# A two-layer network on one core: the pseudo-inverse in two groups, the head choice with its transfers in another order, and fewer cleared tiles

## Chip, cores and metric

The kernel runs on one core of a Trainium2 chip, in one launch. The time is the device time of the whole launch in microseconds (us); shorter is better. The compared value is the median over several runs.

## What is computed

x is 8 batches (NB) of 512 tokens (T) of 256 values (D). The parts that matter here, in the reference's order:

```
# L0_attn, Nystrom attention of batch 0: 8 heads of 64, 64 landmarks
scale = max(sum(abs(x),-1)) * max(sum(abs(x),-2));  z = x.T / scale
for _ in range(6):
    xz = x @ z
    z = 0.25 * z @ (13*I - xz @ (15*I - xz @ (7*I - xz)))
out = attn1 @ (attn2_inv @ (attn3 @ v)) + conv(v)      # then @ out_w + out_b
...
# L0_cond2: an LSTM over the 512 tokens, hidden size 256
...
# L0_ffn: of 16 heads each batch takes 4, by the mean of its tokens
logits = mean(h, tokens) @ Wr + br      # softmax, top 4, gates = softmax of the chosen
q,k,v = h @ Wq[heads] + bq[heads], ...  # attention of the 4 heads, gated, @ Wo + bo
...
# L1_attn: 16 heads, causal, rotary, 4 memory keys; then an RNN and 16 experts
```

## The kernel before

The launch is a row of stages, and each stage is a block with one program per engine: TensorE (PE), VectorE (DVE), ScalarE (ACT), GpSimd (POOL) and SyncE (SP), which issues nearly all transfers. Between two blocks all engines meet. Within a block each engine works through its list in the order in which the code is written, and semaphores tie the lists together. No scheduler moves anything.

**Pseudo-inverse** (`nystrom_stage`, second block, L283 to L362). The 8 heads lie as 4 pairs (LP), each a 128x128 block-diagonal float32 matrix. One product (`prod`, L297) is 4 matmuls, one for each pair, into one PSUM bank of 512 columns; each float32 matmul shows in the trace as 2 weight loads and 2 matmuls, so a product has 8 passes. An iteration (of PINV = 6) is: product xt with z; DVE copies it to y (L343) and makes r = 7I - y (L344); product y with r; r = 15I - that (L346); product y with r; r = 13I - that (L348); then two products, zt with r and r with zt; DVE makes the new z from the first (L350) and ACT the new zt from the second (L360). DVE waits for its own last instruction after each (`step`). Behind the loop come the product with t1 (made at L338), the attention and convolution sums into `po` (L319, L322), one ACT copy of all four banks (L362), the output product (L326) and the bias (L354).

**Head choice** (`ffn0_stage`, first block). DVE sums the tokens of HT, 16 rows of 512 per partition (L1324). PE makes the logits, DVE and ACT the softmax, the top 4 and the gates `g`. SP writes indices and gates to scratch in DRAM and reads them back: `idx` (one row, for SP's own registers), `gate` (two transfers, in which every element of 4 bytes is a piece of its own), and `idb` (the indices on all 128 partitions). From `idb` and the bias tables `bt` DVE picks the biases of the chosen heads (L1344 to L1352) and multiplies one with the gate (L1355). SP fetches `bt` at the start of this block with 6 transfers of single elements (L1288).

**Attention core** (`attention_core`), used by the chosen heads (name `picked`, rope off) and again by L1_attn (name `att`, rope on). DVE first clears its tiles (L947 to L953); all other engines wait for `cleared`, 6. Then ACT and POOL split the tokens in two float16 halves (L1087, L1132), and for `picked` the weights too (`high_weights` L1378, `low_weights` L1381). SP's `select` (L1368 to L1374) fetches the chosen heads' weights for each batch, 4 heads of 3 matrices:

```python
with sp.Fori(0,NB+2) as it:
    sp.wait_ge(c.w_ready,it)
    for kk in range(K0):
        r=sp.value_load(idx[0:1,bass.ds((it%NB)*K0+kk,1)],min_val=0,max_val=H0-1)
        for q,src in enumerate((Wq,Wk,Wv)): ...   # one transfer of 64 KB into wst
```

**LSTM** (`lstm_stage`). 16 turns of a loop with 32 time steps each, 1,100 us in all; SP does nothing in it but fetch a piece of a weight for a side product in each turn.

## Time and profile before

| | us |
|---|---|
| median of 3 runs | 3860.9 |
| the 3 runs | 3855.8, 3860.9, 3861.0 |
| the profiled execution, its own time | 3858.0 |
| its span in the trace | 3856.0 |
| pseudo-inverse block, first to last instruction | 143.1 to 238.3 |
| LSTM block, first projection to last step | 515.2 to 1614.5 |
| head choice, first transfer to last DVE instruction | 1618.4 to 1660.2 |
| chosen heads' attention, PE's first matmul | 1677.5 |
| causal attention, clearing starts, PE's first matmul | 2140.7, 2150.3 |

PE is busy for 3165 us (82% of the span), DVE 2274 us (59%), ACT 1687 us (44%), POOL 1210 us (31%). Such shares are means over stages that have different limits; a time in the table is a position on the trace's own clock, which starts at 0.

### The profile page before, as it was taken

How to read it: one execution, taken by the hardware profiler on the slowest of the kernel's cores; microseconds unless marked ns; L12 is line 12 of the kernel's file. 1: busy time of each engine (PE TensorE's matmuls, PEld its weight loads, DVE VectorE, ACT ScalarE, POOL GpSimd, SP SyncE). 2: the span in 40 equal slices, each digit the busy share in tenths (PEclk: the TensorE clock that was granted, in tenths of full speed). 3: DMA queues.
4: the chain of work that ended last, by engine and by line, in shares of the span. 5: the costliest groups of instructions: out<-in, count | busy, mean ns of one | idle time of the engine just before them, and what ended most of it. 6: DMA issues, size and time to landing. Idle time of an engine off the chain costs nothing. (4 is left out here: it accounts for less than half of the span.)

```text
span 3856.0 us, 143648 instructions
## 1 busy us (share of the span) xinstructions
PE 3165.3 (82%) x58952; PEld 2406.9 (62%) x58952; DVE 2273.7 (59%) x6737; ACT 1686.7 (44%) x5145; POOL 1210.4 (31%) x1528
## 2 busy tenths in 40 slices
PE   8567668898988889649987699999999979999681
PEld 5445358888888888625532366666666657777561
DVE  4447744444444444448866788988889845555333
ACT  2149523333333333237753456555556534444231
POOL 0022420000000000023320456555556554444442
PEclk9789855555555555579998899999999965555686
DMA  4011010000000000010000100000000010010346
GB/s 131 0 38 52 11 44 25 14 24 15 14 25 14 25 14 14 17 33 23 22 7 2 51 2 3 3 2 3 2 3 2 2 54 30 31 34 31 93 116 175
DMA packets 112967, 115.96 MB, mean 30 GB/s; under 512 B 55040, under 2 KB 96457, under 8 KB 112370
## 3 DMA queue, kind: packets, MB, share of 16 engines
q1 hardware_dynamic: 104674, 87.36, 8.0%
q0 software_dynamic: 7824, 21.46, 1.5%
q8 instruction: 403, 6.60, 0.7%
...
## 5 line engine op out<-in xcount | busy, mean ns | idle before, releaser
L660 PE MATMUL banks<-hp,whp 128*128 128x8 f16 x24576 | 740.8, 168 | 116.8 <-DVE hp L727 116.7
L660 PEld LDWEIGHTS banks<-hp,whp 128*128 128x128 f16 x24576 | 697.2, 104 | 177.5 <-DVE hp L727 168.7
L693 ACT ACTIVATE ig<-banks 128x32 f32<-128x32 f32 x512 | 100.9, 197 | 575.9 <-PE banks L660 575.9
L722 DVE SCALAR_TENSOR_TENSOR carry<-ig 128x16 f32<-128x16 f32 x512 | 91.9, 180 | 423.9 <-ACT ig L693 423.9
L630 POOL COPY HT<-hist 128x128 f32 x64 | 21.2, 407 | 985.0 <-DVE hp L732 985.0
L1069 ACT ACTIVATE att_PH<-att_stp 128x1024 f16<-128x1024 f32 (+3 forms) x258 | 183.2, 710 | 300.5 <-PE att_stp L871 300.5
L1720 PEld LDWEIGHTS rnn_banks<-rnn_hp,rnn_whp 128*128 128x128 f16 x6144 | 251.5, 108 | 100.3 <-ACT rnn_hp L1778 69.1
L1720 PE MATMUL rnn_banks<-rnn_hp,rnn_whp 128*128 128x8 f16 x6144 | 285.0, 171 | 33.8 <-ACT rnn_hp L1778 10.0
L638 PE MATMUL banks<-xs,wxp 128*128 128x64 f16 x3168 | 263.6, 241 | 0.0
L1128 POOL TENSOR_TENSOR att_QK<-att_rot,att_QK 128x512 f16<-128x512 f32 x133 | 184.2, 1385 | 243.9 <-ACT att_QK L1061 243.9
L988 DVE TENSOR_TENSOR att_PL<-att_P,att_PH 128x1024 f16<-128x1024 f32 (+3 forms) x257 | 236.7, 959 | 0.5 <-issue 0.2
L1872 DVE TENSOR_TENSOR rnn_hp<-rnn_hist,rnn_hp 128x16 f16<-128x16 f32 x512 | 100.2, 196 | 205.2 <-ACT rnn_hist L1779 200.1
L815 PE MATMUL att_pj<-att_hT,att_w 128*128 128x512 f16 x804 | 200.0, 385 | 23.0 <-POOL att_hT L1132 20.3
L1119 POOL TENSOR_TENSOR att_ab<-att_ab,att_rope 128x512 f32<-128x512 f32 x134 | 169.8, 1268 | 137.2 <-DVE att_ab L961 134.4
L1778 ACT ACTIVATE rnn_hp<-rnn_banks 128x16 f16<-128x16 f32 x512 | 93.7, 183 | 269.4 <-PE rnn_banks L1720 269.4
L971 DVE TENSOR_REDUCE att_mx<-att_sp 128x2 f32<-128x264 f32 (+3 forms) x263 | 209.6, 818 | 0.9 <-PE att_sp L845 0.9
L638 PEld LDWEIGHTS banks<-xs,wxp 128*128 128x128 f16 x3168 | 194.4, 126 | 0.0
L1123 POOL TENSOR_TENSOR att_rot<-att_ab 128x512 f32<-128x512 f32 x134 | 188.4, 1406 | 15.3 <-POOL att_ab L1119 1.0
L884 PE MATMUL att_acc<-att_V,att_PH 128*128 128x65 f16 (+1 forms) x3584 | 181.6, 193 | 5.1 <-DVE att_PL L991 4.6
L1074 ACT ACTIVATE att_P<-att_stp 128x1024 f32<-128x1024 f32 (+3 forms) x258 | 180.5, 700 | 5.3 <-DVE att_PL L988 5.3
L884 PE MATMUL att_acc<-att_V,att_PL 128*128 128x65 f16 x1792 | 176.2, 192 | 0.0
L727 DVE TENSOR_TENSOR hp<-og,tc 128x16 f16<-128x16 f32 x512 | 89.7, 175 | 144.2 <-ACT tc L699 144.2
...
## 6 DMA issues: line engine op xcount, KB each, us to landing
...
```

Of the source, the lines that this page charges most:

```text
L638: last=nc.tensor.matmul(out, wxp[:,wpart,k,col:col+128], xs[:,st,xpart,k,steps], start=False,stop=False,skip_group_check=True)
L660: last=nc.tensor.matmul(out, whp[:,wpart,k,col:col+128], hp[:,k,hpart], start=False,stop=True,skip_group_check=True)
L815: last=nc.tensor.matmul(pj[:,:],c_.w_of(n)[:,wpart,k,col:col+P],h_of(n)[:,xpart,k,PM:PM+T],start=(i==0),stop=(i==5)); i+=1
L884: last=nc.tensor.matmul(out[:,0:wide],p[:,h,at:at+P],V[:,n%4,tt,part,h,0:wide],start=(tt==0 and a==0 and p is PH and part==0),stop=(tt==(R ...
L971: i=nc.vector.tensor_reduce(out=mx[:,:,qt:qt+1],in_=s_ps[:,:,at:at+w_],axis=X_AX,op=ALU.max); at+=w_
L988: i=nc.vector.tensor_tensor(PL[:,:,at:at+w_],P32[:,t%2,:,0:w_],PH[:,:,at:at+w_],ALU.subtract)
L1069: nc.scalar.activation(PH[:,:,at:at+w_],st_ps[:,:,0:w_],ACT.Exp,scale=DH**-0.5)
L1074: i=nc.scalar.activation(P32[:,t%2,:,0:w_],st_ps[:,:,0:w_],ACT.Exp,scale=DH**-0.5)
L1119: nc.gpsimd.tensor_tensor(ab[:,1],ab[:,1],c_.tab[:,1],ALU.mult).then_inc(turned,1)
L1123: nc.gpsimd.tensor_tensor(rot_of(j),ab[:,0],ab[:,1],ALU.add).then_inc(summed,1)
L1128: nc.gpsimd.tensor_tensor(dst[:,1],rot_of(j),dst[:,0],ALU.subtract).then_inc(lo,1)
L1720: last=nc.tensor.matmul(pre(st,par)[:,u,j], whp[:,wpart,k,u*P:u*P+P], hp[:,k,hpart], start=False,stop=True,skip_group_check=True)
```

## The change

It has four parts.

1. **Pseudo-inverse.** The 4 pairs become two groups of 2. Each group has its own PSUM banks (the second borrows `po`) and semaphores (`made`, `y_made`, `copied`, `product`). Every product and every DVE or ACT instruction of the iteration is written twice, once for each group, 256 columns wide. r = 7I - y is now read from PSUM, beside the copy to y. The making of t1 goes behind the first step of the first iteration, the extra copy of z (L339) goes away, DVE no longer waits for itself, and ACT copies the four banks of `po` one by one.
2. **Head choice.** The 6 bias transfers go to the start of the LSTM's block. ACT sums 5 of the 16 token rows. SP no longer waits for the gates before it reads the indices back; `idb` comes before the two gate transfers; behind these SP asks for the 12 weight pieces of batch 0, still in the choice block, and `select` begins with batch 1.
3. **Clearing, rope off.** Only `mparts` and the column of ones are written.
4. **Clearing, rope on.** Of V only the last row of tiles, of PH and PL only the strips between the written parts.

```diff
+HP=LP//2; HW=HP*P
+def bank(g,i): return (ps[i][:,0:HW],po[:,i,0:HW])[g]
+def half(x,g): return x[:,g*HP:(g+1)*HP].rearrange("p j n -> p (j n)")
...
+    def prod(g,i,l,rr):
+        for j in range(HP): last=nc.tensor.matmul(bank(g,i)[:,j*P:(j+1)*P],l[:,g*HP+j],rr[:,g*HP+j],start=True,stop=True)
+        last.then_inc(product[g],1)
+    for g in range(2):
+        for j in range(HP): i=nc.tensor.transpose(bank(g,0)[:,j*P:(j+1)*P],A2b[:,g*HP+j],ident[:,:])
+        i.then_inc(turned,1)
...
     for it in range(PINV):
-        n=3+5*it
-        pe.wait_ge(dv,n); prod(ps[0],xt,z)
-        pe.wait_ge(dv,n+2); prod(ps[1],y,r)
-        pe.wait_ge(dv,n+3)
-        if it: pe.wait_ge(ac,it)
-        prod(ps[2],y,r)
-        pe.wait_ge(dv,n+4)
-        prod(ps[1],zt,r)
-        prod(ps[2],r,zt)
+        for g in range(2):
+            pe.wait_ge(made[g],1+4*it)
+            if it: pe.wait_ge(copied[g],it)
+            prod(g,0,xt,z)
+        for g in range(2):
+            pe.wait_ge(y_made[g],it+1); pe.wait_ge(made[g],4*it+2)
+            prod(g,1,y,r)
+        for g in range(2):
+            pe.wait_ge(made[g],4*it+3)
+            prod(g,2,y,r)
+        for g in range(2):
+            pe.wait_ge(made[g],4*it+4)
+            prod(g,1,zt,r)
+            prod(g,2,r,zt)
...
-    i.then_inc(st,1)
-    pe.wait_ge(ac,1+PINV)
+        i.then_inc(values_out,1)
     for q in range(2):
-        for j in range(LP): i=nc.tensor.matmul(ps[q][:,:],out_w[:,j,q*P:(q+1)*P],o[:,j],start=(j==0),stop=(j==LP-1))
-    i.then_inc(st,1)
+        for j in range(LP):
+            if q==0: pe.wait_ge(o_copied,j+1)
+            i=nc.tensor.matmul(ps[1+q][:,:],out_w[:,j,q*P:(q+1)*P],o[:,j],start=(j==0),stop=(j==LP-1))
+        i.then_inc(projected,1)
...
+    for g in range(2):
+        dve.wait_ge(turned,g+1)
+        nc.vector.tensor_copy(half(xt,g),bank(g,0))
+        nc.vector.tensor_scalar(half(z,g),bank(g,0),rs[:,0:1],None,ALU.mult)
+        nc.vector.tensor_scalar(half(zt,g),half(A2b,g),rs[:,0:1],None,ALU.mult).then_inc(made[g],1)
     for it in range(PINV):
-        s=2+5*it
-        dve.wait_ge(st,s+1)
-        step(nc.vector.tensor_copy(f(y),ps[0][:,:]))
-        step(nc.vector.scalar_tensor_tensor(out=r[:,:,:],in0=idl,scalar=7.0,in1=y[:,:,:],op0=ALU.mult,op1=ALU.subtract))
-        dve.wait_ge(st,s+2)
-        step(nc.vector.scalar_tensor_tensor(out=r[:,:,:],in0=idl,scalar=15.0,in1=g(ps[1][:,:]),op0=ALU.mult,op1=ALU.subtract))
-        dve.wait_ge(st,s+3)
-        step(nc.vector.scalar_tensor_tensor(out=r[:,:,:],in0=idl,scalar=13.0,in1=g(ps[2][:,:]),op0=ALU.mult,op1=ALU.subtract))
-        dve.wait_ge(st,s+4)
-        step(nc.vector.tensor_scalar(f(z),ps[1][:,:],0.25,None,ALU.mult))
+        for step,(i,c) in enumerate(((0,7.0),(1,15.0),(2,13.0))):
+            for g in range(2):
+                dve.wait_ge(product[g],5*it+step+1)
+                if step==0: nc.vector.tensor_copy(half(y,g),bank(g,0)).then_inc(y_made[g],1)
+                nc.vector.scalar_tensor_tensor(out=pairs(r,g),in0=idl,scalar=c,in1=by_pair(bank(g,i)),op0=ALU.mult,op1=ALU.subtract).then_inc(made[g],1)
+            if it==0 and step==0:
+                dve.wait_ge(weighted,1)
+                for j in range(LP): i_=nc.vector.scalar_tensor_tensor(out=t1[:,j],in0=ps[3][:,j*P:(j+1)*P],scalar=i3[:,j:j+1],in1=bd[:,:],op0=ALU.mult,op1=ALU.mult)
+                i_.then_inc(t1_made,1)
+        for g in range(2):
+            dve.wait_ge(product[g],5*it+4)
+            nc.vector.tensor_scalar(half(z,g),bank(g,1),0.25,None,ALU.mult).then_inc(made[g],1)
...
+        for g in range(2):
+            act.wait_ge(product[g],5*it+5)
+            nc.scalar.activation(half(zt,g),bank(g,2),ACT.Copy,scale=0.25).then_inc(copied[g],1)
+    for j in range(LP):
+        act.wait_ge(values_out,j+1)
+        nc.scalar.activation(o[:,j],po[:,j,:],ACT.Copy).then_inc(o_copied,1)
...
+for q,src in enumerate(head_biases):
+    for h in range(2): sp.dma_start(g["bt"][h*DH:(h+1)*DH,q],src.rearrange("(n d) -> d n",d=DH)).then_inc(biases_in,16)
...
-nc.vector.memset(V[:,:,:,:,:,:],0.0).then_inc(cleared,1)
-nc.vector.memset(hT[:,:,:,:,0:max(PM,1)],0.0).then_inc(cleared,1)
+if rope:
+    nc.vector.memset(V[:,:,QT],0.0).then_inc(cleared,1)
+    nc.vector.memset(hT[:,:,:,:,0:PM],0.0).then_inc(cleared,1)
+    for part in (PH,PL):
+        for t in range(1,QT+1): i=nc.vector.memset(part[:,:,P_AT[t]:P_AT[t]+(P if t==QT else PAD)],0.0)
+        i.then_inc(cleared,1)
+    dve.wait_ge(cleared,1)
 nc.vector.memset(mparts[:,:,:],0.0).then_inc(cleared,1)
-nc.vector.memset(PH[:,:,:],0.0).then_inc(cleared,1)
-nc.vector.memset(PL[:,:,:],0.0).then_inc(cleared,1)
-dve.wait_ge(cleared,1)
 nc.vector.memset(V[:,:,:,0,:,DH:DH+1],1.0).then_inc(cleared,1)
-dve.wait_ge(cleared,6)
+dve.wait_ge(cleared,CL)
...
+BA=5
+w=sb("w",[P,2,2,2,3*K0*DH],F16); wst=sb("wst",[P,2,3*K0*DH])
+def load_heads(sp,b,heads_at):
+    for kk in range(K0):
+        r=sp.value_load(idx[0:1,heads_at(kk)],min_val=0,max_val=H0-1)
+        for q,src in enumerate((Wq,Wk,Wv)):
+            at=q*K0*DH+kk*DH
+            sp.dma_start(wst[:,:,at:at+DH],src[:,bass.ds(r*DH,DH)].rearrange("(k p) n -> p k n",p=P)).then_inc(w_loaded,16)
...
-    for q,src in enumerate((bq,bk,bv)):
-        for h in range(2): sp.dma_start(bt[h*DH:(h+1)*DH,q],src.rearrange("(n d) -> d n",d=DH)).then_inc(all_biases,16)
     sp.wait_ge(dv,8)
-    sp.dma_start(i_dram,ti[:,0:K0].bitcast(I32)).then_inc(wr_out,16)
+    sp.dma_start(i_dram,ti[:,0:K0].bitcast(I32)).then_inc(heads_out,16)
     sp.wait_ge(dv,12)
-    sp.dma_start(g_dram,g[:,:]).then_inc(wr_out,16)
-    sp.wait_ge(wr_out,32)
+    sp.dma_start(g_dram,g[:,:]).then_inc(gates_out,16)
+    sp.wait_ge(heads_out,16)
     sp.dma_start(idx[:,:],i_dram.rearrange("(a b) k -> a (b k)",a=1)).then_inc(picked,16)
+    sp.dma_start(idb[:,:],i_dram.rearrange("(a b) k -> a (b k)",a=1).broadcast_to([P,NB*K0])).then_inc(spread,16)
+    sp.wait_ge(gates_out,16)
     for h in range(2):
         sp.dma_start(gate[h*DH:(h+1)*DH,:,:],g_dram.rearrange("b (n h) -> h b n",h=2)[h:h+1].broadcast_to([DH,NB,NP0])).then_inc(bl,16)
-    sp.dma_start(idb[:,:],i_dram.rearrange("(a b) k -> a (b k)",a=1).broadcast_to([P,NB*K0])).then_inc(spread,16)
-    sp.wait_ge(picked,16); sp.wait_ge(bl,32)
+    sp.wait_ge(picked,16)
+    load_heads(sp,0,lambda kk: slice(kk,kk+1))
+    sp.wait_ge(bl,32)
...
+    for b in range(NB-BA,NB): i=nc.scalar.activation(junk[:,b-NB+BA,:],HT[:,1,b,:],ACT.Copy,accum_out=hm[:,1,b:b+1])
+    i.then_inc(half_mean,1)
...
-    nc.vector.tensor_reduce(out=hm[:,:,:],in_=HT[:,:,:,:],axis=mybir.AxisListType.X,op=ALU.add).then_inc(mean,1)
-    dve.wait_ge(mean,1)
+    nc.vector.tensor_reduce(out=hm[:,0,:],in_=HT[:,0,:,:],axis=mybir.AxisListType.X,op=ALU.add)
+    nc.vector.tensor_reduce(out=hm[:,1,0:NB-BA],in_=HT[:,1,0:NB-BA,:],axis=mybir.AxisListType.X,op=ALU.add).then_inc(mean,1)
+    dve.wait_ge(mean,1); dve.wait_ge(half_mean,1)
...
-    with sp.Fori(0,NB+2) as it:
-        sp.wait_ge(c.w_ready,it)
+    with sp.Fori(0,NB+1) as it:
+        sp.wait_ge(w_ready,it+1)
+        load_heads(sp,it+1,lambda kk: bass.ds(((it+1)%NB)*K0+kk,1))
```

**Where instructions stand.** In all of these rows the number comes first where the piece has one, then the line of the kernel, the operation, out<-in and the shape. On DVE the loop of the pseudo-inverse, one iteration before (`pinv_ps` is PSUM; `pinv_y`, `pinv_r`, `pinv_z` are in SBUF):

```order
L343 COPY pinv_y<-pinv_ps 128x512
L344 SCALAR_TENSOR_TENSOR pinv_r<-ident,pinv_y 128x512
L346 SCALAR_TENSOR_TENSOR pinv_r<-ident,pinv_ps 128x512
L348 SCALAR_TENSOR_TENSOR pinv_r<-ident,pinv_ps 128x512
L350 TENSOR_SCALAR pinv_z<-pinv_ps 128x512
```

and the same engine now, with the first group in `pinv_ps` and the second in `pinv_po`:

```order
L352 COPY pinv_y<-pinv_ps 128x256
L353 SCALAR_TENSOR_TENSOR pinv_r<-ident,pinv_ps 128x256
L352 COPY pinv_y<-pinv_po 128x256
L353 SCALAR_TENSOR_TENSOR pinv_r<-ident,pinv_po 128x256
L353 SCALAR_TENSOR_TENSOR pinv_r<-ident,pinv_ps 128x256
L353 SCALAR_TENSOR_TENSOR pinv_r<-ident,pinv_po 128x256
L353 SCALAR_TENSOR_TENSOR pinv_r<-ident,pinv_ps 128x256
L353 SCALAR_TENSOR_TENSOR pinv_r<-ident,pinv_po 128x256
L360 TENSOR_SCALAR pinv_z<-pinv_ps 128x256
L360 TENSOR_SCALAR pinv_z<-pinv_po 128x256
```

Five instructions became ten of half the width, and each group's instruction stands between two of the other's.

On SP the choice block before, from the bias transfers to the first weights (`picked_scratch` holds the indices, `gates_scratch` the gates):

```order
57 L1288 DMA pick_bt<-in_L_ffn_bq_dram 64x16x1 x2
58 L1288 DMA pick_bt<-in_L_ffn_bk_dram 64x16x1 x2
59 L1288 DMA pick_bt<-in_L_ffn_bv_dram 64x16x1 x2
60 L1290 DMA picked_scratch<-pick_ti 8x4
61 L1292 DMA gates_scratch<-pick_g 8x4
62 L1294 DMA sel_idx<-picked_scratch 1x32
63 L1296 DMA sel_gate<-gates_scratch 64x16x1 x2
64 L1297 DMA pick_idb<-picked_scratch 128x32
65 L1273 UNCONDITIONAL_BRANCH
66 L1365 UNCONDITIONAL_BRANCH
67 L1368 UNCONDITIONAL_BRANCH
```

and now:

```order
60 L1316 DMA picked_scratch<-pick_ti 8x4
61 L1318 DMA gates_scratch<-pick_g 8x4
62 L1320 DMA sel_idx<-picked_scratch 1x32
63 L1321 DMA pick_idb<-picked_scratch 128x32
64 L1324 DMA sel_gate<-gates_scratch 64x16x1 x2
65 L1297 TENSOR_LOAD sel_idx
66 L1297 ISA x2
67 L1300 ISA
68 L1300 DMA sel_wst<-in_L_ffn_Wq_dram 128x2x64
69 L1300 DMA sel_wst<-in_L_ffn_Wk_dram 128x2x64
70 L1300 DMA sel_wst<-in_L_ffn_Wv_dram 128x2x64
```

`pick_idb` has changed places with the two gate transfers, and the first weights stand directly behind these, ahead of the block's end.

On DVE the clearing for the causal attention now (before, it was `att_V` 128x2640, `att_hT`, `att_mparts` 128x256, `att_PH` and `att_PL` 128x1792 each, and the ones):

```order
L965 MEMSET att_V 128x4x132
L966 MEMSET att_hT 128x8x2
L968 MEMSET att_PH 128x2x62 x3
L968 MEMSET att_PH 128x2x64
L968 MEMSET att_PL 128x2x62 x3
L968 MEMSET att_PL 128x2x64
L971 MEMSET att_mparts 128x256
L972 MEMSET att_V 128x20x2
```

Twelve short instructions stand where six were.

## Rows read from the trace of the kernel before

**Rows 1.** Stretches: us, busy (x) of PE PEld DVE ACT POOL, granted clock, DMA.

```profile
160.00:170.00 10.00, 6.72 (x41) 6.15 (x40) 3.45 (x5) 0.60 (x1) 0.00 (x0) 0.84 0.01 2
260.00:400.00 140.00, 105.55 (x1922) 73.66 (x1918) 109.35 (x379) 138.30 (x215) 35.63 (x54) 1.00 0.16 54
520.00:600.00 80.00, 70.52 (x2080) 65.92 (x2076) 32.66 (x185) 27.99 (x148) 8.74 (x22) 0.53 0.05 17
```

**Rows 2.** Timeline of one iteration: start us, us, engine, line, out<-in, [idle before].

```profile
162.61 1.31 PEld L297 LDWEIGHTS pinv_ps<-pinv_z,pinv_xt 128*128 128x128 f32 x8
...
165.68 1.16 PE L297 MATMUL pinv_ps<-pinv_r,pinv_y 128*128 128x128 f32 x8 [1.58 <-DVE pinv_r L344]
166.95 0.69 DVE L346 SCALAR_TENSOR_TENSOR pinv_r<-ident,pinv_ps 128x512 f32<-128x512 f32 x1 [1.32 <-PE pinv_ps L297]
...
171.00 1.83 PEld L297 LDWEIGHTS pinv_ps<-pinv_zt,pinv_r 128*128 128x128 f32 x8
...
172.71 1.37 PEld L297 LDWEIGHTS pinv_ps<-pinv_z,pinv_xt 128*128 128x128 f32 x8
```

**Rows 3.** Timeline: DVE's instructions on 128 and on 256 columns of PSUM.

```profile
148.94 1.12 DVE L338 SCALAR_TENSOR_TENSOR pinv_t<-pinv_ps,lm_i,lm_bd 128x128 f32<-128x128 f32 x4 [2.81 <-PE pinv_ps L302]
...
255.88 0.41 DVE L445 TENSOR_TENSOR edge_kv<-edge_g,edge_va 128x256 f32<-128x256 f32 x1
```

**Rows 4.** Timeline: first product of the loop, first behind it, and the tail.

```profile
150.65 0.97 PEld L297 LDWEIGHTS pinv_ps<-pinv_z,pinv_xt 128*128 128x128 f32 x8 [2.02 <-DVE pinv_r L339]
...
214.96 0.97 PEld L297 LDWEIGHTS pinv_ps<-pinv_t,pinv_zt 128*128 128x128 f32 x8 [1.04 <-issue]
...
226.06 1.88 ACT L362 ACTIVATE pinv_o<-pinv_po 128x2048 f32<-128x2048 f32 x1 [11.20 <-PE pinv_po L322]
...
227.98 8.83 PE L326 MATMUL pinv_ps<-pinv_o,lm_out_w 128*128 128x512 f32 x16 [1.98 <-ACT pinv_o L362]
...
235.37 0.19 PEld L326 LDWEIGHTS pinv_ps<-pinv_o,lm_out_w 128*128 128x128 f32 x1 [0.24 <-issue]
```

**Rows 5.** Timeline of the head choice, SP's issue and DVE.

```profile
1618.71 8.69 DVE L1324 TENSOR_REDUCE pick_hm<-HT 128x16 f32<-128x8192 f32 x1
...
1632.73 0.21 SPq L1294 DMA_DIRECT2D sel_idx<-picked_scratch  x1
1632.99 1.30 SPq L1296 DMA_DIRECT2D sel_gate<-gates_scratch  x2
1634.33 3.12 SPq L1297 DMA_DIRECT2D pick_idb<-picked_scratch  x1
1654.24 0.43 DVE L1344 CAST pick_heads<-pick_heads_i 128x512 f32<-128x512 int32 x1 [22.71 <-DMA pick_idb<-picked_scratch]
...
1660.03 0.17 DVE L1355 TENSOR_TENSOR sel_gated_bias<-sel_bias,sel_gate 128x16 f32<-128x16 f32 x1
```

**Rows 6.** The two gate transfers, from issue to landing.

```profile
DMA to landing us min/median/max: 12.5/16.4/20.3
```

**Rows 7.** Timeline of the start of the chosen heads' attention.

```profile
1662.50 0.42 SPq L1374 DMA_DIRECT2D sel_wst<-in_L_ffn_Wq_dram  x1
...
1664.73 1.82 DVE L947 MEMSET picked_V<- 128x2112 uint32 x1 [4.52 <-issue]
...
1671.31 1.15 ACT L1087 ACTIVATE picked_hT<-HT 128x512 f16<-128x512 f32 x2 [40.46 <-DVE picked_V L953]
...
1672.39 1.48 ACT L1378 ACTIVATE sel_w<-sel_wst 128x1536 f16<-128x1536 f32 x1
...
1677.54 2.72 PE L815 MATMUL picked_pj<-picked_hT,sel_w 128*128 128x512 f16 x6 [49.37 <-POOL sel_w L1381]
```

**Rows 8.** Timeline of the start of the causal attention.

```profile
2140.66 2.26 DVE L947 MEMSET att_V<- 128x2640 uint32 x1 [1.42 <-PEq L44]
...
2147.18 1.15 ACT L1087 ACTIVATE att_hT<-HT 128x512 f16<-128x512 f32 x2 [12.03 <-DVE att_V L953]
```

**Rows 9.** PE's idle time ahead of L660 that nothing released: us, times.

```profile
  issue: 8.0, 16
```

More of the change, by code:

```diff
@@ L295, in _ @@
             def _(pe):
-                def prod(dst,l,rr):
-                    for j in range(LP): i=nc.tensor.matmul(dst[:,j*P:(j+1)*P],l[:,j],rr[:,j],start=True,stop=True)
-                    i.then_inc(st,1)
-                for j in range(LP): i=nc.tensor.transpose(ps[0][:,j*P:(j+1)*P],A2b[:,j],ident[:,:])
-                i.then_inc(st,1)
+                def prod(g,i,l,rr):
+                    for j in range(HP): last=nc.tensor.matmul(bank(g,i)[:,j*P:(j+1)*P],l[:,g*HP+j],rr[:,g*HP+j],start=True,stop=True)
+                    last.then_inc(product[g],1)
@@ new lines, in _ @@
+                    for g in range(2):
+                        pe.wait_ge(made[g],4*it+4)
+                        prod(g,1,zt,r)
+                        prod(g,2,r,zt)
+                pe.wait_ge(t1_made,1)
+                for g in range(2):
+                    pe.wait_ge(copied[g],PINV); pe.wait_ge(made[g],1+4*PINV)
+                for j in range(LP): i=nc.tensor.matmul(ps[0][:,j*P:(j+1)*P],zt[:,j],t1[:,j],start=True,stop=True)
+                i.then_inc(inverse_out,1)
+                pe.wait_ge(t2_made,1)
@@ L351, in _ @@
-                dve.wait_ge(st,2+5*PINV+1)
-                step(nc.vector.tensor_copy(f(t2),ps[0][:,:]))
-                dve.wait_ge(st,2+5*PINV+3)
-                for q in range(2): i=nc.vector.tensor_scalar(xg[:,q],ps[q][:,:],out_b[:,q:q+1],None,ALU.add)
-                step(i)
+                for g in range(2):
[3 more added lines that the diff above has]
+                    nc.vector.tensor_scalar(half(zt,g),half(A2b,g),rs[:,0:1],None,ALU.mult).then_inc(made[g],1)
@@ L356, in _ @@
+                dve.wait_ge(inverse_out,1)
+                nc.vector.tensor_copy(t2[:,:,:].rearrange("p j n -> p (j n)"),ps[0][:,:]).then_inc(t2_made,1)
+                for q in range(2):
+                    dve.wait_ge(projected,q+1)
+                    nc.vector.tensor_scalar(xg[:,q],ps[1+q][:,:],out_b[:,q:q+1],None,ALU.add)
             @block.scalar
@@ L358, in _ @@
                 for it in range(PINV):
-                    act.wait_ge(st,2+5*it+5)
-                    nc.scalar.activation(f(zt),ps[2][:,:],ACT.Copy,scale=0.25).then_inc(ac,1)
-                act.wait_ge(st,2+5*PINV+2)
-                nc.scalar.activation(o[:,:,:],po[:,:,:],ACT.Copy).then_inc(ac,1)
+                    for g in range(2):
+                        act.wait_ge(product[g],5*it+5)
[3 more added lines that the diff above has]
+                    nc.scalar.activation(o[:,j],po[:,j,:],ACT.Copy).then_inc(o_copied,1)
 def adjacency_stage(nc, XT, HT, xg, rows_in, cols_in, vals_in, wq_w, wk_w, wv_w, wv_b, cols_dram):
@@ L601, in _ @@
         def _(sp):
+            ctx.enter_context(nc.allow_non_contiguous_dma(reason="biases by head"))
+            for q,src in enumerate(head_biases):
+                for h in range(2): sp.dma_start(g["bt"][h*DH:(h+1)*DH,q],src.rearrange("(n d) -> d n",d=DH)).then_inc(biases_in,16)
             with loop(nc,sp,NIT) as it:
@@ L753, in attention_core @@
     ROWS=5 if rope else 4
+    CL=6 if rope else 2
     PAD=P-PM
@@ L2173, in build @@
         late=ctx.enter_context(ExitStack()); g={}
-        for n,shape in (("up",[P,2,D]),("down",[P,2,D]),("mask",[NB*RANK,NB]),("wT",[P,4,2,NB*RANK]),("wR",[NB*RANK,2,D]),("nw",[P,2]),("eps",[P,1]),("ones",[P,P])): g[n]=late.enter_context(nc.sbuf_tensor("adapt_"+n,shape,F32))
+        for n,shape in (("up",[P,2,D]),("down",[P,2,D]),("mask",[NB*RANK,NB]),("wT",[P,4,2,NB*RANK]),("wR",[NB*RANK,2,D]),("nw",[P,2]),("eps",[P,1]),("ones",[P,P]),("bt",[P,3,H0])): g[n]=late.enter_context(nc.sbuf_tensor("adapt_"+n,shape,F32))
         soon=late.enter_context(ExitStack())
@@ L2184, in build @@
         prepare_stage(nc,wx,wh,bias,g,early,ident)
-        lstm_stage(nc,XT,HT,wx,wh,bias,h0T,g,a["L1_cond_W2"],ident)
+        lstm_stage(nc,XT,HT,wx,wh,bias,h0T,g,a["L1_cond_W2"],ident,[a["L0_ffn_"+n] for n in ("bq","bk","bv")])
         soon.close()
-        ffn0_stage(nc,XT,HT,*[a["L0_ffn_"+n] for n in ("Wq","bq","Wk","bk","Wv","bv","Wr","br","Wo","bo")],ident,g_dram,i_dram)
+        ffn0_stage(nc,XT,HT,*[a["L0_ffn_"+n] for n in ("Wq","Wk","Wv","Wr","br","Wo","bo")],g["bt"],ident,g_dram,i_dram)
         cond1_stage(nc,XT,HT,g)
```

59 lines of the change are left out of this document (20 added, 39 removed).

## The prediction

> **What bounds the kernel now.** I read the page first. No engine bounds the whole: the stages run one behind another, and all four parts of the change lie where one stage waits for itself. So I went to the timeline of each place.
>
> In the pseudo-inverse PE and DVE take turns. A product of all four pairs needs 1.27 us until DVE can start on it (165.68 to 166.95), DVE needs 0.69 us, and meanwhile PE stands still; an iteration takes 172.71 - 162.61 = 10.1 us [rows 2], and the loop runs from 150.65 to 214.96 [rows 4]. The reader should also see the clock: a product's 8 passes take 1.16 us in one place of the same iteration and 1.83 us of weight loads in another [rows 2], and over 10 us the granted clock is 0.84, a third of the time at the lower of its two levels [rows 1].
>
> In the head choice DVE sums for 8.69 us. Then the last DVE work begins at 1654.24, when the copy of the indices (`idb`) is there, and ends at 1660.2 [rows 5]. `idb` holds 16 KB, but it was issued behind the two gate transfers, and the slower of these takes 20.3 us [rows 6]: issued at about 1633.6, it lands at 1653.9, and `idb` shows 0.3 us later. The bias transfers are waited for only there, long after they have landed.
>
> At the start of both attentions everything waits for DVE's clearing: 1664.73 to 1671.31 and 2140.66 to 2147.18 [rows 7, 8].
>
> **The pseudo-inverse, worked out.** First the pieces. Four DVE instructions on 128 columns take 1.12 us, 0.28 each, and one on 512 takes 0.69 [rows 2, 3]; the line through both gives 0.42 us at 256, and an instruction of that width is there with 0.41 [rows 3]. At the upper clock a pass takes 0.12 us of PE's time (1.16 less the last pass's tail of about 0.28, over 7); a group has 4, so PE is held for 0.48, and DVE can start 1.27 - 4 x 0.12 = 0.79 after the group's product did.
>
> Now I walk one iteration, A and B being the groups. A's first product starts at 0, y at 0.79, r at 1.21, done 1.63. B's y and r follow, done 2.47. A's second product starts at 1.68, its result is there at 2.47, r until 2.89, third product 2.94, result 3.73, r until 4.15. A's two last products start at 4.2 and hold PE until 5.15; B's two follow until 6.1. A's z and zt are long done, so the next iteration starts at 6.1. PE is nearly the limit: 40 passes of 0.12 are 4.8 us. At the lower clock a pass takes about 0.22 (1.83 over 8, the first being longer [rows 2]), 40 passes are 8.8 and the walk gives 9.0. So an iteration takes 6.1 to 9.0 instead of 10.1.
>
> Which clock? The lone products, between which PE idled about half the time, ran at the upper level, and the pair run back to back behind them at the lower, until it rose again. In the new order PE has work for 80% of an iteration. The adjacency stage shows 105.55 us of 140 busy at a clock of 1.00; against that stands the LSTM, 70.52 of 80 busy at 0.53 [rows 1], with matmuls of 8 columns. The pseudo-inverse has 128 columns, like the first. I take the upper clock for five sixths of the time: 6.1 + 2.9/6 = 6.6. Six iterations save 6 x 3.5 = 21.
>
> Ahead of the loop: the products for t1 end at 148.9 [rows 3], and the first inverse product came only at 150.65, behind t1 and the copy. It can now start at once: 1.75 saved. But the 1.12 for t1 now lie between A's first and second step, where DVE is the later one: 1.1 lost. Behind the loop PE waits for B's zt too, as it did for all of zt: 0. PE waited 1.92 us for the copy of `po` [rows 4]; three of the four copies are now under PE's work and the fourth under the first three output matmuls: 1.9 saved. PE had cooled in that wait: its 16 passes took 8.83, the last ones 0.43 each (0.19 + 0.24) [rows 4], which would make 6.9: 1.9 saved if it stays busy. One of two final DVE instructions of 0.7 goes under PE: 0.7. A hand-over between engines costs 0.04 to 0.05 (ACT's copy ends at 227.94, PE starts at 227.98 [rows 4]); the 30 extra ones may cost 1.5. Together 21 + 0.65 + 4.5 - 1.5 = **24.7 us**. All at the upper clock it is 27.6; all at the lower, 10.3.
>
> **The head choice.** 11 of 16 rows stay on DVE: 8.69 x 5/16 = 2.7 saved. ACT's five cost 0.57 each (1.15 for two on 512 columns [rows 7]); they would have to cost over 1.2 to be late. The chain to the gates is unchanged, so the first gate transfer goes out when the gates are in DRAM, 1632.7 - 2.7 = 1630.0 (`idx` went at 1632.73 on that release [rows 5]), the second 0.65 later, and it lands 20.3 on: 1651.0. `idb` now goes first; its 6.0 us of DVE work (1654.24 to 1660.2) lie under the gates, and only the product with the gate, 0.17, is behind them. The block ends at 1651.2 instead of 1660.2: **9.0 saved**. Why did `idb` take 3.12 us to issue [rows 5]? Either it has that price, or it stood behind 2048 elements. The gate transfers have 1024 pieces each and needed 0.65, so I take the second; otherwise 2.8 are lost again.
>
> The biases cost nothing in the LSTM: SP is idle there, they are asked for ahead of the first step, and the first weight piece is needed 16 steps later. Their 4.5 us on SP's queue here were covered by DVE's sum.
>
> **Clearing.** Rope off: from 1664.73 to 1671.31, 6.6 us; what stays is 256 words and a short one. From 2.26 us for 2640 words and 1.82 for 2112 [rows 7, 8] a word costs 0.83 ns and an instruction 0.07; so 0.5 with the semaphore: **6.1 saved**. PE starts 6.2 after ACT (1671.31 to 1677.54), if the weights are there. They are now behind the gates in SP's order and due when ACT's tokens are done: ACT would start at 1651.2 + 4.5 + 0.5 = 1656.2 and want them at 1657.4, 6.4 after the gates. From first issue to ACT's start on them took 9.9 before (1662.50 to 1672.39 [rows 7]), but paced by the issue; now they are issued long before, so I cost them at 0, at most 9.9 - 6.4 = 3.5.
>
> **Sum.** 24.7 + 9.0 + 6.1 + 4.1 = 43.9. Against the profiled execution's own 3858.0 (span 3856.0) that is 3814; the median is 2.9 above that execution, so 3817 against the median. I say 3816, 1.2% faster.
>
> **Rivals.**
> *The clock stays low in the loop.* For it: the LSTM's row, and that the clock fell in the very stretch the change works on. Against it: adjacency's row. It gives 10.3 instead of 24.7, so 3831.
> *The clock stays high throughout and the hand-overs are free.* 27.6 + 1.5 for the pseudo-inverse instead of 24.7: 3812; it is the near end of the forecast.
> *The gates' queue is the new wait.* `idb` costs its 3.12 on issue and the weights land up to 3.5 late, behind the gates. For it: `idb`, 16 KB, did stand behind the gates for 16 us. Against it: 6.4 us of slack. 6.3 less saved: 3822.
> *Slower.* One mechanism could: the code moves, and the loops' jumps back find their target later. PE idles 8.0 us in 16 times at the LSTM's jump, 0.5 each [rows 9]; DVE showed 4.52 with nothing to wait for after one change of block [rows 7]. At 4.5 a turn the LSTM loses 64 and the kernel ends at 3880; it decides from 2.8 us more a turn, (3861 - 3816)/16. Nothing in the loop's own code changes, so it is unlikely.
> *It does nothing.* The parts are all on the path that the timeline shows; only a loss as large as the gain, in a place that I don't see, would do it.
>
> **Chances.** Forecast with its near end 0.62, low clock 0.18, gates' queue 0.13, slower 0.04, nothing 0.03. What can be told from no change is 0.2%, 8 us. Faster 0.93, same 0.03, slower 0.04. The range runs from 3806 (all at the upper clock, and as the median of three moves by 5) to 3832 (low clock).
>
> **What the profile after would show.** An iteration of 6.1 to 6.6 us, the granted clock above 0.9 in it, DVE at 0.42 for 256 columns; the inverse product behind the loop near 190; no gap ahead of the output product and 0.43 for each of its passes. `idb` within 3 us of its issue, the DVE work done by 1638, gated_bias at 1651 on this trace's clock shifted by the gain before it; PE's first matmul of the chosen heads 6.2 behind ACT's first. About 2.4 us of clearing ahead of the causal attention. The LSTM's length unchanged within 1 us. I am wrong if the iteration stays above 7.5, if ACT waits for the weights, or if the loops' turns grow.

## The result and the profile after

The changed kernel takes 3805.5 us (median of 6 runs, 3803.9 to 3807.6), the kernel before beside it 3861.1 (3855.8 to 3869.9): a ratio of 0.985 [0.984, 0.987]. The forecast was 3816 with a range from 3806 to 3832; the result lies 0.5 us below it. The direction was right, and the saving was undersized: 43.9 us forecast and 54.0 measured from one profiled execution to the other (3858.0 to 3803.9; on the spans of their traces 3856.0 to 3802.0). On another chip the ratio was 0.985 [0.984, 0.987] again.

Where the gain stands, read as how far ahead of the trace of before each place is:

| place | before | after | ahead | forecast of the part |
|---|---|---|---|---|
| pseudo-inverse block starts | 143.1 | 143.5 | -0.4 | |
| next block, POOL's first instruction | 239.3 | 206.3 | 33.1 | 24.7 |
| head choice, SP's first transfer | 1618.4 | 1586.6 | 31.7 | 0 |
| clearing starts, rope off | 1664.7 | 1625.4 | 39.3 | 9.0 (7.6 came) |
| ACT starts on the tokens | 1671.3 | 1625.9 | 45.4 | 6.1 (6.1 came) |
| clearing starts, rope on | 2140.7 | 2094.0 | 46.7 | 0 |
| ACT starts on the tokens | 2147.2 | 2096.1 | 51.1 | 4.1 (4.4 came) |
| RNN, PE's first step | 3128.4 | 3072.2 | 56.2 | 0 |
| end of the span | 3856.0 | 3802.0 | 54.0 | 0 |

So the pseudo-inverse brought 8.7 more than forecast (33.4 against its own start), the causal attention is 5 us shorter than its clearing explains, and the head choice missed 1.4. The four parts have 51.5 of the 54.0 us; the other 2.5 are what the unedited stretches gain and lose between them (-0.4, -1.4, 1.3, 5.1 and -2.2 in the order of the table).

**The pseudo-inverse.** First the stretches of the loop in the trace after: start and end, length, busy time and count of each engine, granted clock, DMA share, GB/s. They answer to [rows 1, 4].

```profile
core 0: us, PE busy (x) PEld busy (x) DVE busy (x) ACT busy (x) POOL busy (x), PEclk, DMA share, GB/s
149.70:156.20 6.50, 5.36 (x42) 4.67 (x41) 4.44 (x14) 0.38 (x1) 0.00 (x0) 1.00 0.00 0
156.20:185.70 29.50, 27.31 (x204) 23.94 (x202) 20.27 (x51) 3.83 (x10) 0.00 (x0) 1.00 0.01 1
```

Then the timeline of the last iteration and of what follows it (start, length, engine, line, operation, shape, idle time before it), which answers to [rows 2, 4]:

```profile
179.89 0.61 PE L301 MATMUL pinv_ps<-pinv_z,pinv_xt 128*128 128x128 f32 x4
180.54 0.42 DVE L352 COPY pinv_y<-pinv_ps 128x256 f32<-128x256 f32 x1 [0.47 <-PE pinv_ps L301]
...
180.62 0.68 PE L301 MATMUL pinv_po<-pinv_z,pinv_xt 128*128 128x128 f32 x4
180.88 0.41 DVE L353 SCALAR_TENSOR_TENSOR pinv_r<-ident,pinv_ps 128x256 f32<-128x256 f32 x1
...
181.44 0.68 PE L301 MATMUL pinv_ps<-pinv_r,pinv_y 128*128 128x128 f32 x4
...
186.61 1.13 PE L327 MATMUL pinv_ps<-pinv_t,pinv_zt 128*128 128x128 f32 x8 [0.68 <-ACT pinv_zt L371]
...
197.48 7.13 PE L339 MATMUL pinv_ps<-pinv_o,lm_out_w 128*128 128x512 f32 x16
197.60 0.60 ACT L374 ACTIVATE pinv_o<-pinv_po 128x512 f32<-128x512 f32 x1 [1.64 <-PE pinv_po L334]
```

Five iterations fill the 29.5 us, 5.9 each, PE is busy for 27.3 of them and its clock is at its upper level throughout; while DVE copies one group's y (180.54), PE is on the other's product (180.62), and the first group's second product (181.44) starts 0.15 us after its r is done. Behind the loop PE no longer waits ahead of the output product, and its 16 passes take 7.13 instead of 8.83, with the last copy of `po` (197.60) under them.

**The head choice.** Timeline of the block after, answering to [rows 5, 7]:

```profile
1597.82 0.35 SPq L1321 DMA_DIRECT2D pick_idb<-picked_scratch  x1
1598.37 1.32 SPq L1324 DMA_DIRECT2D sel_gate<-gates_scratch  x2
1600.70 0.43 DVE L1376 CAST pick_heads<-pick_heads_i 128x512 f32<-128x512 int32 x1 [3.53 <-DMA pick_idb<-picked_scratch]
1600.99 1.82 SPq L1300 DMA_DIRECT2D sel_wst<-in_L_ffn_Wq_dram  x1
1602.91 2.30 SPq L1300 DMA_DIRECT2D sel_wst<-in_L_ffn_Wk_dram  x1
...
1619.87 0.18 DVE L1387 TENSOR_TENSOR sel_gated_bias<-sel_bias,sel_gate 128x16 f32<-128x16 f32 x1 [13.42 <-DMA sel_gate<-gates_scratch]
1620.52 0.37 SPq L1300 DMA_DIRECT2D sel_wst<-in_L_ffn_Wq_dram  x1
...
1621.50 0.42 SPq L1300 DMA_DIRECT2D sel_wst<-in_L_ffn_Wv_dram  x1
1625.44 0.27 DVE L971 MEMSET picked_mparts<- 128x256 uint32 x1 [5.39 <-DVEq L44]
1625.78 0.09 DVE L972 MEMSET picked_V<- 128x32 f16 x1
1625.89 1.15 ACT L1106 ACTIVATE picked_hT<-HT 128x512 f16<-128x512 f32 x2 [29.41 <-DVE picked_V L972]
1626.95 1.47 ACT L1405 ACTIVATE sel_w<-sel_wst 128x1536 f16<-128x1536 f32 x1
1632.13 2.72 PE L832 MATMUL picked_pj<-picked_hT,sel_w 128*128 128x512 f16 x6 [38.32 <-POOL sel_w L1408]
```

`idb` takes 0.35 us to issue and is there 2.9 behind it; DVE's work on the biases is long done when the gates land, 21.5 us behind their first issue. But now SP is the last engine of the block: its weight issues, forecast at nothing, take 1.4 to 2.3 us each while the gates' pieces drain, the ninth 0.8 and the last three 0.4, and the last ends at 1621.92. The block change is then 3.5 us behind SP's end and 5.4 behind DVE's; before it was 4.5 behind DVE's. ACT doesn't wait for the weights (1626.95), and PE starts 6.24 behind ACT, 6.23 before.

What the DMA engines did meanwhile, in two stretches of the same trace (the last two columns are their busy share and GB/s):

```profile
1602.00:1610.00 8.00, 0.00 (x0) 0.00 (x0) 4.35 (x9) 0.00 (x0) 0.00 (x0) 0.50 0.05 0
1618.00:1623.50 5.50, 0.00 (x0) 0.00 (x0) 0.18 (x1) 0.00 (x0) 0.00 (x0) 0.50 0.65 143
```

While the gates drain, about one engine in 16 is busy (0.05) and nothing to speak of moves, though weight transfers of 64 KB have been issued from 1600.99 on; from 1618 the weights come at 143 GB/s. So they did stand behind the gates. The Trainium skill, "DMA: Bandwidth & Descriptors", section "Queues, rings and completion order", has each engine take its issuer's descriptors in ring order; the trace agrees as far as it goes, as the weights move only when the gates have drained. It doesn't tell which engines held the gates, but a share of 0.05 is one engine's worth of 16, so that the others did nothing for the weights either; why not stays open.

**The clearing, rope on,** answering to [rows 8]:

```profile
2093.98 0.50 DVE L965 MEMSET att_V<- 128x528 uint32 x1 [0.98 <-PEq L44]
...
2094.47 0.57 DVE L968 MEMSET att_PH<- 128x124 uint32 x4
2095.02 0.57 DVE L968 MEMSET att_PL<- 128x124 uint32 x4
2096.09 1.15 ACT L1106 ACTIVATE att_hT<-HT 128x512 f16<-128x512 f32 x2 [7.37 <-DVE att_V L972]
2099.28 2.72 PE L832 MATMUL att_pj<-att_hT,att_w 128*128 128x512 f16 x6 [15.43 <-POOL att_hT L1151]
```

From the first of these instructions to ACT's start it takes 2.1 us instead of 6.5.

### The profile page after: what moved, and what is told of

The parts are those of the page before. It is cut to its first block and busy times, and to the rows that moved or that the text cites. A ratio compares the mean times of both kernels' runs of the same rounds, so it can differ in the third digit from the quotient of the medians.

```text
span 3802.0 us, 143685 instructions
## 1 busy us (share of the span) xinstructions
PE 3158.1 (83%) x58952; PEld 2397.4 (63%) x58952; DVE 2259.8 (59%) x6772; ACT 1691.5 (44%) x5164; POOL 1209.7 (32%) x1528
```

## Experiments

All ratios are against the kernel before, run on the same chip beside the experiment; a median that stands alone is one run.

### Each part alone

Three kernels are the kernel before with the diff of one part: the pseudo-inverse; the head choice; both changes to the clearing.

> The kernel before with the new pseudo-inverse alone. Theory 1 (the parts add up, and the forecast under-sized this one): the whole trace of after is 33 us ahead where the pseudo-inverse block ends, so this kernel's time is 3861 - 33 = 3828, its iteration 5.88 us. Theory 2 (the missing 10 us come from the parts working on each other, or from how the execution of before happened to fall): the pseudo-inverse is worth the forecast's 24.7, 3836. What happens behind the second block is to be read too: where the stages in which nothing was edited (the conditioning stage with the 8 reciprocals, the causal attention) are again 3.8 and 5.9 us shorter than in the trace of before, that gain belongs to no edit of them.

Measured: 3830.9 against 3866.9, ratio 0.990 [0.989, 0.992], 38 us [33, 44]. The next block begins at 206.0, against 239.0 and 239.2 in the two other kernels of this group, which have the old loop. Theory 1: 33 us of the gain are in the block, as in the changed kernel, and the interval of the median holds them.

> The kernel before with the new head choice alone (biases fetched at the LSTM, token sums shared, new order on SP's queue, weights of batch 0 asked for early). Theory 1: from the block's first transfer to the start of clearing it takes 38.8 us instead of 46.4, as in after, 7.6 saved; the LSTM is within 1 us of before; 3853. Theory 2 (the early weights bring something of their own once the clearing doesn't hide them, or the extra 10 us come from here): 3845 or less. Theory 3 (the weights behind the gates hurt): ACT waits for weights, 3856 or more.

Measured: 3859.8 against 3866.9, ratio 0.998 [0.997, 0.999], 8 us [4, 11]. Theory 1 on the whole: from SP's first transfer (1622.28) to the clearing (1662.06) it takes 39.8 us, 6.6 less than before.

> The kernel before with the two changes to the clearing alone. With rope off the weights are here still asked for in the attention's own block: 6.1 less of clearing, but they go out only with the block, and ACT started on them 9.9 us behind the first issue in the trace of before, which is 1662.50 + 9.9 = 1672.4 and no earlier without the clearing. Theory 1 (the weights are what ACT and PE wait for once the clearing is short): rope off saves about 0, rope on 4.4, 3857. Theory 2 (they come sooner and the clearing was the whole wait): 10.5 saved, 3850. If the attention over all heads gains 5.9 more than its clearing here, the gain comes with this edit: 3844.

Measured: 3856.4 against 3866.9, ratio 0.997 [0.996, 0.998], 10 us [7, 15]. The trace tells more than the time. Timeline of the start of the chosen heads' attention:

```profile
1663.58 0.42 SPq L1377 DMA_DIRECT2D sel_wst<-in_L_ffn_Wq_dram  x1
...
1665.71 1.15 ACT L1090 ACTIVATE picked_hT<-HT 128x512 f16<-128x512 f32 x2 [33.80 <-DVE picked_V L956]
...
1673.66 1.48 ACT L1381 ACTIVATE sel_w<-sel_wst 128x1536 f16<-128x1536 f32 x1 [6.80 <-DMA sel_wst<-in_L_ffn_Wv_dram]
1678.46 1.01 PE L816 MATMUL picked_pj<-picked_hT,sel_w 128*128 128x512 f16 x2 [49.22 <-POOL sel_w L1384]
```

ACT is ready early and then waits 6.80 us for the weights: 10.1 from SP's first issue to ACT's start on them, 9.9 before. With rope off, the clearing alone brings nothing, as theory 1 said; its 6.1 us are only there because the weights are asked for in the block before. Rope on brings 4.4. Of the other 6 us of this kernel's gain 5 are in the causal attention (906.4 us from its first to its last product with V, 911.4 in the trace of before), and that doesn't come with the edit: see the last experiment.

By ratios the three parts add up to 56 us; the changed kernel has 57.

### One group instead of two

The kernel with the new pseudo-inverse alone, and in it:

```diff
-HP=LP//2; HW=HP*P
+HP=LP; HW=HP*P
-for g in range(2):          # everywhere in the block
+for g in range(1):
```

> The new pseudo-inverse alone, but with all four pairs in one group: DVE without waits on itself, r from PSUM, t1 behind the first step, the four banks of po copied one by one. Theory 1 (the overlap of two groups makes the gain of the loop, and the clock rises because PE no longer idles): an iteration stays at 9.8 to 10.1 us with a granted clock of about 0.84, only start and tail gain, 6 us in all, 3855. Theory 2 (the waits of DVE on itself and the copy in between cost much of it): an iteration of 8.5 or less, 3845.

Measured: 3863.3 against 3866.9, ratio 0.9985 [0.998, 0.999], 6 us [2, 9]; but not for the expected reason. Stretch of the loop and two of its lines:

```profile
174.00:222.00 48.00, 34.14 (x137) 30.25 (x138) 12.04 (x18) 1.84 (x4) 0.00 (x0) 0.50 0.00 0
```

```profile
187.95 2.05 PE L301 MATMUL pinv_ps<-pinv_z,pinv_xt 128*128 128x128 f32 x8 [0.78 <-ACT pinv_zt L371]
201.70 2.05 PE L301 MATMUL pinv_ps<-pinv_z,pinv_xt 128*128 128x128 f32 x8 [0.78 <-ACT pinv_zt L371]
```

Both theories are wrong. From the third iteration on the clock was at its lower level for the rest of the loop, a product of 8 passes takes 2.05 us instead of 1.13, an iteration 13.75 (187.95 to 201.70), and the next block begins at 252.0, 13 us later than with the old loop. A loop in which DVE waits less is slower, because of the clock. DVE's waits are not all that differs from the old loop: here PE waits for ACT's zt ahead of the first product of each iteration (the 0.78 in both lines), while the old loop asked for it only ahead of the third, and ran the first straight behind the last two. Whether that extra break is what keeps the clock down was not tried by itself. That the kernel as a whole was no slower is due in the main to later stages in which nothing was edited (conditioning and causal attention together 10 us shorter than in the trace of before).

### The same, with PE kept busy

```diff
+def filler(n):
+    for j in range(n): nc.tensor.matmul(po[:,j%4,0:P],xt[:,0],xt[:,0],start=True,stop=True)
-prod(g,0,xt,z)
+prod(g,0,xt,z); filler(4)
-prod(g,1,y,r)
+prod(g,1,y,r); filler(2)
-prod(g,2,y,r)
+prod(g,2,y,r); filler(2)
```

> The kernel with one group (the new pseudo-inverse alone, four pairs together), plus matmuls whose result nobody reads, into a free bank: 4 behind the first product of an iteration, 2 each behind the second and the third, in the time in which PE waits for DVE. Everything else stands in the same order and waits for the same. Theory 1 (the clock falls because PE stands still between the products): the granted clock in the loop is 1.00 instead of 0.50, a product takes 1.13 us instead of 2.05 and an iteration 9.1 instead of 12.1; six of them make the kernel some 18 us faster than one_group, in spite of more work. Theory 2 (the clock falls from something else, such as the load of float32 products): it stays at 0.50, the extra passes are in the way, an iteration takes 12.5 or more.

Measured: 3837.3 against 3864.0, ratio 0.993 [0.992, 0.995]. Stretch of the loop, and two products of one place, one iteration apart:

```profile
150.00:196.00 46.00, 35.91 (x279) 32.38 (x278) 17.79 (x29) 2.98 (x5) 0.00 (x0) 1.00 0.00 1
```

```profile
168.00 1.13 PE L301 MATMUL pinv_ps<-pinv_z,pinv_xt 128*128 128x128 f32 x8 [0.78 <-ACT pinv_zt L373]
168.96 1.06 PE L304 MATMUL pinv_po<-pinv_xt 128*128 128x128 f32 x8
177.27 1.13 PE L301 MATMUL pinv_ps<-pinv_z,pinv_xt 128*128 128x128 f32 x8 [0.78 <-ACT pinv_zt L373]
```

Theory 1. Eight useless matmuls in an iteration bring the clock to 1.00 and the iteration from 13.75 to 9.27 us; the next block begins at 225.0, 27 us earlier than without them. The two kernels were measured on two chips: by their medians this one is 26 us faster than one group without fillers, by their ratios to the kernel before 20. It also gives a rough split of the gain of the real change: an iteration took 10.7 us on the mean before, takes about 9.3 in one group at the upper clock, and 5.9 in two. The 3.4 between the last two are the overlap, less what the fillers and the wait for zt cost; the 1.4 between the first two are the clock, mixed with DVE's dropped waits and that same wait for zt.

The Trainium skill, "TensorE: Matmul & The Clock Gate", section "HAM oscillation — how this bites in real kernels", tells of a kernel whose waits, once in every tile, bring the low clock back in every tile. Here the waits are for DVE and ACT instead of for data and last 0.78 to 1.47 us, and the low clock holds over several iterations; the pair of runs agrees with the page in that it is the waits that bring it.

### DVE waits for itself again

```diff
+dve.wait_ge(y_made[g],it+1)       # behind y
+dve.wait_ge(made[g],4*it+2+step)  # behind each r
+dve.wait_ge(made[g],4*it+5)       # behind z
```

> The changed kernel, with DVE waiting for itself after each instruction of the loop, as before. Theory 1 (two instructions of 256 columns back to back start 0.34 us apart, and a wait in between makes 0.47 of it; PE has some 0.4 us of gaps in an iteration): only the y and r pairs of the first step are on the path, an iteration takes 6.1 to 6.2 instead of 5.88, and the kernel 2 us more. Theory 2 (hand-overs cost as the forecast allowed and add up): 6.5 or more, or the clock falls again.

Measured: 3808.0. Timeline of one iteration's first y and r, and the y one iteration on:

```profile
165.50 0.42 DVE L353 COPY pinv_y<-pinv_ps 128x256 f32<-128x256 f32 x1 [0.47 <-PE pinv_ps L301]
165.96 0.42 DVE L355 SCALAR_TENSOR_TENSOR pinv_r<-ident,pinv_ps 128x256 f32<-128x256 f32 x1
171.76 0.42 DVE L353 COPY pinv_y<-pinv_ps 128x256 f32<-128x256 f32 x1 [0.47 <-PE pinv_ps L301]
```

y and r start 0.46 apart instead of 0.34, and an iteration takes 6.26 instead of 5.88, 2.3 us over six. That is theory 1. But from its first product to the inverse product the loop takes 40.6 us instead of 36.9: the first iteration takes 8.4 instead of 6.6, as in it the clock falls once more.

```profile
156.00:162.00 6.00, 5.32 (x34) 4.84 (x34) 3.20 (x9) 0.77 (x2) 0.00 (x0) 0.83 0.00 0
```

In the seven other traces with two groups the same stretch has 1.00. So in this one trace the waits cost 3.8 us, of which 1.5 are the clock's, which theory 2 had named; against the 27.4 that the loop gained they are a small part.

### The order on SP's queue

```diff
 for h in range(2): sp.dma_start(gate...)
+sp.dma_start(idb...)              # moved from ahead of the gates to here
```

> The changed kernel, with the transfer of the indices to all partitions (idb) behind the two gate transfers again, but ahead of the weights. Theory 1 (what is issued behind the gates' pieces comes only after them): DVE's work on the biases starts at the gates' landing, 33.3 us behind the block's start, and ends 6.2 later at 39.5, the block is 4.2 to 6 us longer than in after, where SP was last at 35.3. Theory 2 (the queue is not in order): idb is there 3 us behind its issue, and nothing changes.

Measured: 3813.3.

```profile
1600.17 1.32 SPq L1323 DMA_DIRECT2D sel_gate<-gates_scratch  x2
1601.54 3.10 SPq L1324 DMA_DIRECT2D pick_idb<-picked_scratch  x1
...
1621.84 0.43 DVE L1376 CAST pick_heads<-pick_heads_i 128x512 f32<-128x512 int32 x1 [22.86 <-DMA pick_idb<-picked_scratch]
```

Theory 1: the issue takes its 3.1 us again, as in [rows 5], and the indices come 19 us later, with the gates. The block is 43.1 us long up to the clearing, against 38.8.

> The changed kernel, with the 12 weight transfers of batch 0 issued ahead of the two gate transfers. Theory 1 (SP's issues are slow only because they stand behind the gates' pieces): each of the twelve takes 0.4 us, SP's last issue is the second gate transfer, the gates go out 5.8 us later and land 20.9 behind that, so the block ends 3.9 to 5 later than in after (35.3 behind its start there). Theory 2 (the twelve transfers are slow to issue by themselves): they keep their 0.8 to 2.3 each, and the block ends 18 us later.

In this kernel `load_heads` stands ahead of the two gate transfers. Measured: 3811.2. SP's weight issues take 0.4 each; DVE's last instruction:

```profile
1607.70 1.35 SPq L1326 DMA_DIRECT2D sel_gate<-gates_scratch  x2
1629.03 0.17 DVE L1387 TENSOR_TENSOR sel_gated_bias<-sel_bias,sel_gate 128x16 f32<-128x16 f32 x1 [22.55 <-DMA sel_gate<-gates_scratch]
```

Theory 1 in its mechanism: the gates land 21.3 behind their issue with or without weights about. The price was undersized, 7.5 us instead of 4 to 5: between two heads SP also reads an index, so that the gates go out 9.3 later and not 5.8.

### The gates as whole rows, a version that beats both

```diff
-for h in range(2):
-    sp.dma_start(gate[h*DH:(h+1)*DH,:,:],g_dram.rearrange("b (n h) -> h b n",h=2)[h:h+1].broadcast_to([DH,NB,NP0])).then_inc(bl,16)
+sp.dma_start(gates_b[:,:],g_dram.rearrange("(a b) k -> a (b k)",a=1).broadcast_to([P,NB*K0])).then_inc(bl,16)
...
+for h in range(2): i=nc.vector.tensor_copy(gate[h*DH:(h+1)*DH,:,:],gates_b[h*DH:(h+1)*DH,:].rearrange("p (b n h) -> p h b n",b=NB,h=2)[:,h])
```

> The changed kernel as it is, on the chip and beside the runs that the next two are compared with. If the parts add up (36.0 + 7.1 + 10.5 = 53.6 by the medians of the kernels with one part each, or 33.2 + 7.6 + 6.1 + 4.4 = 51.3 by the places in the traces), it is 51 to 57 us ahead of the kernel before.

> The changed kernel, with the gates fetched as whole rows of 32 to all 128 partitions, as the indices are, in one transfer instead of two with 1024 elements each; DVE then picks each half's gates with two small copies. Theory 1 (the gates' 2048 pieces of 4 bytes are what the block waits for, and what holds back SP's issues behind them): the gates are there 2.5 to 3.5 us behind their issue instead of 20.9, SP's twelve weight issues take 0.4 each instead of up to 2.3, the block ends with DVE's work on the biases, at about 20 us behind its start instead of 35.3, and the kernel is 14 to 15 us faster than the changed one, 3791 on the chip of the first runs. Theory 2 (the weights' transfers, 12 of 64 KB, or the row trip through DRAM are what takes the time): under 5 us.

> As the kernel with the gates in whole rows, and ACT sums 7 of the 16 token rows instead of 5. DVE's sums were 6.1 us at 11 rows, 0.56 a row, so 9 rows take 5.0; ACT's seven at 0.64 take 4.5, and its table load of 1.3 behind them ends at 5.8, ahead of the first Exp at 7.8. 1.1 us faster than with 5 rows, 15 to 16 in all against the changed kernel. If ACT is the later one: nothing or slower.

| kernel | median us | ratio to before (3860.0) |
|---|---|---|
| the changed kernel | 3801.7 | 0.9852 [0.984, 0.987] |
| gates as whole rows | 3790.9 | 0.9817 [0.980, 0.983] |
| the same, ACT sums 7 rows | 3787.2 | 0.9809 [0.979, 0.983] |

The changed kernel is 58 us ahead by these medians and 57 by the ratio, at the far end of what was expected.

The trace of the second:

```profile
1599.74 0.35 SPq L1323 DMA_DIRECT2D pick_gates_b<-gates_scratch  x1
1601.14 0.41 SPq L1300 DMA_DIRECT2D sel_wst<-in_L_ffn_Wq_dram  x1
1602.07 0.43 DVE L1375 CAST pick_heads<-pick_heads_i 128x512 f32<-128x512 int32 x1 [3.52 <-DMA pick_idb<-picked_scratch]
...
1607.86 0.35 DVE L1386 COPY sel_gate<-pick_gates_b 64x16 f32<-64x16 f32 x2
1608.63 0.42 SPq L1300 DMA_DIRECT2D sel_wst<-in_L_ffn_Wv_dram  x1
1611.93 0.27 DVE L971 MEMSET picked_mparts<- 128x256 uint32 x1 [3.51 <-PEq L44]
```

Theory 1: DVE never waits for the gates, every weight issue takes 0.4, and from SP's first transfer (1587.98) to the clearing it takes 23.95 us, 14.9 less than in the changed kernel. Of this 10.8 show in the median; the profiled executions differ by 9.3, and the trace shows 2 of the rest given back in the causal attention (908.5 us against 906.6). Seven rows on ACT bring some 1 us in the block, and 3.7 between medians whose intervals overlap.

### The kernel before once more

> The kernel before once more, for its trace on another chip. If the 5.9 us by which the causal attention was shorter in the changed kernel hang on the execution and not on the kernel, its length from the first to the last product with V may come out at 906 as well as at 911 to 913 here. The pseudo-inverse is expected as it was: block end at 239.0 to 239.4, granted clock 0.84 in an iteration of 10.1. The conditioning stage, which took 90.2 from its first to its last output product, is expected anywhere between 85 and 93.

Measured: 3863.4. The attention is 912.4 us long (911.4 in the first trace), so it doesn't hang on the execution. Over all traces the attention is 911 to 913 in the kernel before (twice), with the pseudo-inverse alone and with the head choice alone; 905 to 907 in the changed kernel (twice), with the clearing alone, in one group, in one group with fillers, and in the last three with an edit of order or waits; 908.5 with the gates in whole rows (twice). One group and two groups differ only 1,900 us earlier, and yet one has 906.6 and the other 912.8. So some 5 us of the changed kernel's gain hang on the kernel as a whole and on none of its parts; what sets it stays open.

The pseudo-inverse of this execution: the next block begins at 241.7 instead of 239.3, and an equal stretch of the loop has a granted clock of 0.67 where [rows 1] has 0.84. The old loop's clock moves from one execution to the next.

## Why the prediction was wrong, and where it was right

**Pseudo-inverse, 24.7 forecast, 33.4 measured.** Right were: two groups hide DVE under PE; the tail (4.5 forecast, from the inverse product to the block's end 24.3 before and 19.7 now, 4.7); the copy of `po`; 256 columns at 0.42; the start (1.75 forecast, 1.3 measured). The step that failed is the loop: 18.4 forecast (21 less 1.1 for t1 and 1.5 for hand-overs), and 27.4 measured (64.3 from its first product to the inverse product before, 36.9 now). Three mis-sized terms make up the 9.0.
- The length before. I multiplied one iteration of 10.1 by six. The loop's own ends were in my rows, 150.65 and 214.96 [rows 4]: 64.3, or 10.7 each, since the first iteration took 12 and the others 10.5 on the mean. That is 3.7.
- "I take the upper clock for five sixths of the time", 6.6 for an iteration. The clock was at 1.00 in all of it, and the all-upper walk of 6.1 came out at 5.9, as a pass takes 0.11 and not 0.12 and two DVE instructions start 0.34 apart and not 0.42. Six times 0.72 is 4.3, of which 3.0 are the clock.
- The allowance of 1.5 for hand-overs and the 1.1 for t1: 36.9 is six times 5.88 plus 1.6, of which 0.7 are in the first iteration, where t1 is made, and 0.9 ahead of the inverse product, where PE waits for the last zt. That is the last 1.0.

The rival "the clock stays high throughout and the hand-overs are free" was the right one. It was counted as the forecast's near end and priced at 3812, which leaves out the loop's length before. That PE's idle time is what the clock turns on in this loop is shown by one_filled against one_group.

**Head choice, 9.0 forecast, 7.6 measured.** The sums (6.1 us instead of 8.7, 2.6 saved), `idb` ahead of the gates, the bias work under them and its 0.35 us of issue came as forecast, and the gates landed 33.3 behind the block's start, where 32.7 was forecast. What failed is "now they are issued long before, so I cost them at 0", of the weights: they do not make ACT wait, but their issues end behind the gates' landing, and SP closes the block. That is the rival "the gates' queue is the new wait" in a form that I had not seen, on SP itself, for about 0.9 us of the 1.4; the other 0.6 is the later landing.

**Clearing, 6.1 and 4.1 forecast, 6.1 and 4.4 measured.** only_clear shows what the forecast had said of the weights: without the early transfers the first of them is worth nothing.

**Elsewhere.** The biases cost nothing in the LSTM: from its first to its last DVE copy of the history it takes 1093.1 in only_clear and 1094.0 in only_choice, 1091.9 in the trace of before. No turn of a loop grew; the slower rival didn't come. The 5 us in the causal attention were no part of the forecast, and would not have been had it been right in every term; with what other unedited stretches lose, 2.5 of them are left. That is luck, and more than the 0.5 by which the result lies outside the range. Without it the forecast's error is 7.6 us: 8.7 too little in the pseudo-inverse, 0.3 in the clearing, and 1.4 too much in the head choice.
